# A language-model tower on one core: the router's logits taken with other products, W2 loaded with the second slab's rows, and filler products for TensorE in the last turn and in the router

**Profile.** How to read it: one execution, slowest core, us unless ns; L and a number is a source line. 1 busy time by engine, 2 the same in 40 slices (tenths; PEclk the granted TensorE clock), 3 DMA queues, 4 the chain that set the end, 5 groups by cost and what they waited for, 6 DMA issues and landing times.

```text
span 515.6 us, 23404 instructions
## 1 busy us (share of the span) xinstructions
PE 439.6 (85%) x10719; PEld 361.2 (70%) x10719; DVE 296.6 (58%) x657; ACT 208.1 (40%) x447; POOL 167.1 (32%) x153
## 2 busy tenths in 40 slices
PE   1578999989999799999999999996765569999992
PEld 1457768768777576877777787785653559999991
DVE  4556677487589238758947946925434414444341
ACT  1364564574375146537538535602112012222220
POOL 4723433153142305314233412503000054554421
PEclk9986899999999779999999999967766579999997
DMA  7300000000004700000000000000101567887720
GB/s 251 102 20 2 3 4 5 4 4 4 25 5 153 302 3 4 24 25 5 23 26 4 24 25 4 25 23 4 46 22 43 163 201 210 255 247 216 255 73 31
DMA packets 14703, 36.89 MB, mean 72 GB/s; under 512 B 2154, under 2 KB 7150, under 8 KB 14478
## 3 DMA queue, kind: packets, MB, share of 16 engines
q1 hardware_dynamic: 10862, 24.24, 14.5%
q0 software_dynamic: 3744, 11.15, 7.0%
HBM read 28.18 MB, written 7.21 MB: 69 GB/s over the span
## 4 chain that ended last, share of the span: by engine, by line
PE 67%; DVE 21%; ACT 4%; DMA 3%; issue 3%; POOL 0%; DVEq 0%; ACTq 0%; POOLq 0%
PE ps L1240 8%; PE ps L1250 8%; DVE arena L542 6%; PE ps L835 6%; PE ps L842 6%; PE ps L954 3%; PE ps L847 2%; PE ps L1094 2%; PE ps L1204 2%; PE ps L854 2%; PE ps L1219 1%; PE ps L894 1%; PE ps L929 1%; DVE arena L569 1%; PE ps L934 1%
## 5 line engine op out<-in xcount | busy, mean ns | idle before, releaser
L542 DVE SCALAR_TENSOR_TENSOR arena<-arena 128x256 f32<-128x256 f32 x96 | 58.4, 658 | 5.5 <-PE ps L894 4.5
L317 POOL DMA_INDIRECT arena<-kept,arena x23 | 22.1, 961 | 83.1 <-DVE arena L795 53.9
L1240 PEld LDWEIGHTS ps<-arena 128*128 128x128 f32 x368 | 46.1, 197 | 4.0 <-issue 2.8
L1240 PE MATMUL ps<-arena 128*128 128x128 f32 x368 | 46.6, 281 | 2.2 <-ACT arena L497 2.2
L1250 PE MATMUL ps<-arena 128*128 x184 | 43.6, 379 | 0.0
L835 PE MATMUL ps<-arena 128*128 128x256 f32 x128 | 37.3, 443 | 2.6 <-DVE arena L542 2.6
L497 ACT COPY arena<-ps 128x256 f32<-128x256 f32 x23 | 8.5, 371 | 71.4 <-PE ps L1229 71.4
L1250 PEld LDWEIGHTS ps<-arena 128*128 128x128 f32 x184 | 33.1, 190 | 4.0 <-issue 0.2
L842 PE MATMUL ps<-arena 128*128 128x256 f32 x128 | 35.0, 420 | 0.0
L835 PEld LDWEIGHTS ps<-arena 128*128 128x128 f32 x128 | 26.9, 220 | 8.2 <-issue 3.1
L285 POOL TENSOR_TENSOR arena<-arena 128x512 f32<-128x512 f32 x8 | 8.3, 1042 | 70.0 <-ACT arena L377 70.0
(11 more groups left out here) (276 smaller groups left out, 1070.3 us busy)
## 6 DMA issues: line engine op xcount, KB each, us to landing
arena<-W SPq DMA_DIRECT2D x23, 514.0 KB, 4.6
kept<-arena SPq DMA_DIRECT2D x16, 256.0 KB, 2.5
arena<-W SPq DMA_DIRECT2D x8, 512.0 KB, 7.1
arena<-W SPq DMA_DIRECT2D x4, 256.0 KB, 4.6
arena<-b SPq DMA_DIRECT2D x1, 1024.0 KB, 11.9
arena<-consts SPq DMA_DIRECT2D x1, 822.0 KB, 4.9
arena<-kept,arena POOLq DMA_INDIRECT x23, 3.9
out<-arena POOLq DMA_INDIRECT x23, 4.4
```

The costliest lines, as they stand in the source:

```text
L317: pool.indirect_dma_start(out=x_s[q % XB].rearrange("p w x -> p (w x)"), out_offset=None, in_=kept[:, :], in_offset=bass.IndirectOffsetOnA ...
L542: last = V.scalar_tensor_tensor(out=mix[j % 3][:, p, :], in0=xx[:, p].rearrange("p b t -> p (b t)"), scalar=mixed_by[MIXES[j]][:, p:p + 1] ...
L1240: last = mm(ps[:, 2 + b, m * 128:(m + 1) * 128], W1_s[q % WB][:, p * HID + m * 128:p * HID + (m + 1) * 128], x_sT[b][:, p, :], start=p == ...
```

**Old kernel.**

- median of the runs shown: 515.95 us
- the profiled execution: 517.4 us
- its span, first to last instruction: 515.6 us
- mean granted clock of TensorE, 1.0 is 2.4 GHz: 0.904
- PE busy: 439.6 us, 85%
- DVE (VectorE) busy: 296.6 us, 58%
- ACT (ScalarE) busy: 208.1 us, 40%
- POOL (GpSimd) busy: 167.1 us, 32%
- chain that ended last: PE 67%, DVE 21%, ACT 4%, DMA 3%, issue 3%

**Computes.**

```python
h = take(weight.T, tokens) + bias
h = h + attn(layernorm(h))      # time mix with a recurrent state, below
h = h + ffn(layernorm(h))       # each token goes to one of 8 experts
```

```python
S = S * w + (S @ a)[..., None] * b + v[..., None] * k
y = S @ r
```

```python
logits = (x @ w_red) @ (wg / norm(wg)).T          # 8 experts
scores, idx = softmax(logits).max(1), logits.argmax(1)
o = (gelu(x @ W1[idx] + b1[idx]) @ W2[idx] + b2[idx]) * scores
```

**Change tried.** The x half of the logits is no longer a step of its own. `P.lv` multiplies xT with `wl` as the weights (eight columns of the array, beside the 32 of v1) and so gets the logits of a slab with the expert in the partition; ScalarE copies them to `low_x`, `P.rt` transposes them back, and ScalarE scales them there. The z half becomes eight more columns of Wo: `wo_sb` holds Wo and `wz` side by side, and `O.out` makes 264 columns per tile, in two banks, 6 and 7, or 2 and 3 for the last two slabs. zT of those two slabs goes to bank 0. The semaphores `lx_ok` and `lz_ps` go.

SP issues W2 and b2 when the second slab's rows are there, ahead of `keep(0)`. In the last turn 21 unit products (the identity times ln_w, 256 columns, into bank 1, read by nobody) stand between the steps, as `U.` with their number, and eight more behind the one-hot products. `N.xn` of slab 6 stands behind `O.sq` of slab 7. The wait for the last output writes stands on SP instead of GpSimd.

```diff
 ORDER = ...
-... P.v:1 R.X:1 Q.X1:0 P.lv:1 ...
+... P.v:1 Q.X1:0 P.lv:1 ...
-LAST = """Q.X0:7 O.red:6 O.yn:6 Q.T0:7 N.st:5 Q.X1:7 N.rs:5 N.lm:5 Q.T1:7 O.zT:6 N.xn:5 Q.X2:7 Q.T2:7 Q.W0:7 O.out:6 O.add:6 Q.X3:7 N.st:6 Q.T3:7 N.rs:6 N.lm:6
-N.xn:6 Q.A0:7 R.M:5 Q.S0:7 Q.W1:7 R.M:6 Q.A1:7 Q.S1:7 O.sq:7 O.red:7 O.yn:7 O.zT:7 O.out:7 R.M:7 O.add:7 N.st:7 N.rs:7 N.lm:7 N.xn:7""".split()
+LAST = """Q.X0:7 U.1a:7 O.red:6 O.yn:6 Q.T0:7 U.2b:7 N.st:5 Q.X1:7 U.1c:7 N.rs:5 N.lm:5 Q.T1:7 U.1d:7 O.zT:6 N.xn:5 Q.X2:7 U.1e:7 Q.T2:7 U.2f:7 Q.W0:7 O.out:6 O.add:6 Q.X3:7 U.1g:7 N.st:6
+Q.T3:7 U.1h:7 N.rs:6 N.lm:6 Q.A0:7 R.M:5 U.1i:7 Q.S0:7 U.1j:7 Q.W1:7 R.M:6 U.1k:7 Q.A1:7 U.1l:7 Q.S1:7 U.5m:7 O.sq:7 N.xn:6 O.red:7 O.yn:7 O.zT:7 U.1n:7 O.out:7 U.1o:7 R.M:7 O.add:7
+N.st:7 N.rs:7 N.lm:7 N.xn:7""".split()
...
-            keep(0)
+            sp.wait_ge(s["rows_in1"], 16 * CH)
             for e in range(E):
                 sp.dma_start(W2_sb[:, e * HC * C:(e + 1) * HC * C], W2[e]).then_inc(s["w2_in"], 16)
             sp.dma_start(b2_sb, b2[:, :]).then_inc(s["b2_in"], 16)
-            for i in range(1, SLABS):
+            for i in range(SLABS):
                 keep(i)
...
                 elif step == "P.lv":                     # ScalarE
                     act.wait_ge(s["lv_ps"], n)
+                    A.copy(low_x[32:32 + E, :], ps[32:32 + E, 0, 0:NT])
                     A.copy(low_v[0:32, :], ps[0:32, 0, 0:NT]).then_inc(s["lv_ok"], 1)
-                    for c in range(CH):
-                        last = A.activation(from_x[:, i * CH + c, :], ps[:, 0, C + c * E:C + (c + 1) * E], ACT.Identity, scale=std1[...])
-                    last.then_inc(s["lx_ok"], 1)
...
                 elif step == "P.rt":                     # ScalarE
                     act.wait_ge(s["rt_ps"], n)
                     after(act, "rtv_ok", i)
+                    for c in range(CH):
+                        A.activation(from_x[:, i * CH + c, :], ps[:, 1, 16 + c * E:16 + (c + 1) * E], ACT.Identity, scale=std1[...])
                     A.copy(rt, ps[:, 1, 0:UN]).then_inc(s["rt_ok"], 1)
...
                 elif step == "O.out":                    # VectorE
-                    dve.wait_ge(s["lx_ok"], n)
-                    dve.wait_ge(s["lz_ps"], n)
-                    V.tensor_tensor(logits[:, rows, :], ps[:, 6, C:C + CH * E]..., from_x[:, rows, :], ALU.add)...
+                    at = 2 if i >= SLABS - 2 else 6
+                    dve.wait_ge(s["rt_ok"], n)
+                    dve.wait_ge(s["o_ps"], n)
+                    V.tensor_tensor(logits[:, rows, :], ps[:, at:at + CH, C:C + E], from_x[:, rows, :], ALU.add)...
...
+            def unit(n):
+                pe.wait_ge(s["tokb_ok"], SLABS)
+                for _ in range(n):
+                    mul(ps[:, 1, 0:C], ident, ln_w, start=True, stop=True)
...
-                elif step == "R.X":                      # PE
...
-                    for c in range(CH):
-                        for p in range(2):
-                            mul(ps[:, 0, C + c * E:C + (c + 1) * E], xT[:, p, c + 1, :], wl[:, p, :], start=p == 0, stop=p == 1)
-                elif step == "P.lv":
+                elif step == "P.lv":
...
                     for kt in range(2):
-                        last = mul(ps[0:32, 0, 0:NT], v1_sb[:, kt, :], mix[2][:, kt, :], ...)
+                        mul(ps[0:32, 0, 0:NT], v1_sb[:, kt, :], mix[2][:, kt, :], ...)
+                        last = mul(ps[32:32 + E, 0, 0:NT], wl[:, kt, :], xT[:, kt, 1:CH + 1, :]..., ...)
...
                 elif step == "P.rt":                     # PE
                     pe.wait_ge(s["rk_ok"], n)
                     for c in range(CH):
+                        nc.tensor.transpose(ps[:, 1, 16 + c * E:16 + (c + 1) * E], low_x[32:32 + E, c * 128:(c + 1) * 128], ident[32:32 + E, 32:32 + E])
+                    for c in range(CH):
...
+                elif step[:2] == "U.":
+                    unit(int(step[2]))
                 elif step == "O.out":                    # PE
-                    if i == SLABS - 2:
-                        pe.wait_ge(s["t_ok"], 4 * SLABS - 1)
-                    else:
-                        after(pe, "s_ok0", i + 2, 1 * SLABS)
+                    if i < SLABS - 2:
+                        after(pe, "s_ok0", i + 2)
+                    if i == SLABS - 1:
+                        pe.wait_ge(s["slab_ok"], i)
                     pe.wait_ge(s["zT_ok"], n)
-                    after(pe, "logits_ok", i)
                     for c in range(CH):
-                        for p in range(2):
-                            last = mul(ps[:, 6, C + c * E:C + (c + 1) * E], zT[:, p, c * 128:(c + 1) * 128], wz[:, p, :], ...)
-                    last.then_inc(s["lz_ps"], 1)
-                    by_token(w_sb["o"], zT, 3 if i == SLABS - 2 else 7).then_inc(s["o_ps"], 1)
+                        for kt in range(2):
+                            last = mul(ps[:, at + c, 0:C + E], zT[:, kt, c * 128:(c + 1) * 128], wo_sb[:, kt, :], ...)
+                    last.then_inc(s["o_ps"], 1)
...
             mm(ps[:, 4, 128:256], ones_sb, ...).then_inc(s["route_ps"], 1)
+            unit(8)
             pe.wait_ge(s["wanted_ok"], 1)
```

More of the change, by code:

```diff
@@ L118, in build @@
         bias_rows = carve(C)
-        w_sb = {k: carve(2, C) for k in "rkvo"}
+        w_sb = {k: carve(2, C) for k in "rkv"}
+        wo_sb = carve(2, C + E)
         w1_sb, a1_sb, v1_sb, g1_sb = carve(2, 64), carve(2, 64), carve(2, 32), carve(2, 128)
@@ L146, in build @@
         attn_end = at[0]
-        woT, wz = carve(2, 2, 128), carve(2, E)
-        from_x, std1 = carve(TILES, E), carve(TILES)
+        woT = carve(2, 2, 128)
+        from_x, std1, low_x = carve(TILES, E), carve(TILES), carve(NT)
         W2_sb = carve(E * HC * C)
@@ L262, in _ @@
                 load_w(q)
+            for b in range(2):
+                sp.wait_ge(s[f"o_out{b}"], 16 * ((SORTED + 1 - b) // 2))
         @block.gpsimd
@@ L332, in _ @@
                                         in_=o_s[q % 2], in_offset=None).then_inc(s[f"o_out{q % 2}"], 16)
-            for b in range(2):
-                pool.wait_ge(s[f"o_out{b}"], 16 * ((SORTED + 1 - b) // 2))
         @block.scalar
@@ L479, in emit @@
                     act.wait_ge(s["fold_ps"], 5)
[L480 removed]
+                    A.copy(wo_sb[:, :, C:C + E], ps[:, 6, 0:2 * E].rearrange("p (a e) -> p a e", a=2)).then_inc(s["fold_ok"], 1)
                 elif step == "O.zT":
                     act.wait_ge(s["zT_ps"], n)
[L483 removed]
+                    A.copy(flat(zT), ps[:, 0 if i >= SLABS - 2 else 7, :]).then_inc(s["zT_ok"], 1)
             for step, i in turns():
@@ L679, in emit @@
                     rows = slice(i * CH, (i + 1) * CH)
-                    dve.wait_ge(s["lx_ok"], n)
-                    dve.wait_ge(s["lz_ps"], n)
-                    V.tensor_tensor(logits[:, rows, :], ps[:, 6, C:C + CH * E].rearrange("p (t e) -> p t e", e=E), from_x[:, rows, :], ALU.add).then_inc(s["logits_ok"], 1)
+                    at = 2 if i >= SLABS - 2 else 6
+                    dve.wait_ge(s["rt_ok"], n)
+                    dve.wait_ge(s["o_ps"], n)
+                    V.tensor_tensor(logits[:, rows, :], ps[:, at:at + CH, C:C + E], from_x[:, rows, :], ALU.add).then_inc(s["logits_ok"], 1)
                 elif step == "O.add":
@@ L685, in emit @@
                     dve.wait_ge(s["o_ps"], n)
-                    rows = res[:, i * CH:(i + 1) * CH, :].rearrange("p t c -> p (t c)")
-                    V.tensor_tensor(rows, ps[:, 3 if i == SLABS - 2 else 7, :], rows, ALU.add).then_inc(s["slab_ok"], 1)
+                    at = 2 if i >= SLABS - 2 else 6
+                    rows = res[:, i * CH:(i + 1) * CH, :]
+                    V.tensor_tensor(rows, ps[:, at:at + CH, 0:C], rows, ALU.add).then_inc(s["slab_ok"], 1)
                 elif step == "N.st":
@@ L861, in emit @@
                     pe.wait_ge(s["xn_ok"], n)
-                    after(pe, "lx_ok", i)
+                    after(pe, "lv_ok", i)
                     for p in range(2):
@@ L887, in emit @@
                     after(pe, "g_ok", i)
-                    after(pe, "lx_ok", i)
-                    for c in range(CH):
-                        for p in range(2):
-                            mul(ps[:, 0, C + c * E:C + (c + 1) * E], xT[:, p, c + 1, :], wl[:, p, :], start=p == 0, stop=p == 1)
-                elif step == "P.lv":
                     for kt in range(2):
-                        last = mul(ps[0:32, 0, 0:NT], v1_sb[:, kt, :], mix[2][:, kt, :], start=kt == 0, stop=kt == 1)
+                        mul(ps[0:32, 0, 0:NT], v1_sb[:, kt, :], mix[2][:, kt, :], start=kt == 0, stop=kt == 1)
+                        last = mul(ps[32:32 + E, 0, 0:NT], wl[:, kt, :], xT[:, kt, 1:CH + 1, :].rearrange("p c t -> p (c t)"), start=kt == 0, stop=kt == 1)
                     last.then_inc(s["lv_ps"], 1)
@@ L1187, in emit @@
                         for kt in range(2):
```

(2 more changed lines are left out.)

18 lines of the change are left out of this document (9 added, 9 removed).

**Predicted.** TensorE was taken to set the pace in the turns. The terms -8.9 - 5.25 + 2.4 - 6.35 - 6.6 = -24.7 took the profiled 517.4 us to 492.7; the median, 1.45 lower, gave 491, range 482 to 503.

**Outcome.** Faster: a run takes 4.5% less time than it did.

The changed kernel takes 495.26 us (median of 4, 490.47 to 496.7), the kernel before beside it 518.45 (513.99 to 521.0): the ratio is 0.9545, interval 0.9442 to 0.9649. The prediction said 491 against 515.95, between 482 and 503. The profiled execution took 496.7 us.

A forecast was written before the change was run, and what follows sets the result against it.

The forecast's parts named there:

- W2 earlier, -8.9: Long turn of 49.56 us: issuing W2 early makes it a plain turn, 8.9 us less, with nothing lost in the prologue.
- The z half, -0.93 a turn: Line 1204 (0.99 us) goes and the output product grows by 0.06: 0.93 us less in each of turns 1 to 5.
- The x half, -0.75 + 0.3 a turn: Step R.X leaves the chain, 0.75 us less in turns 0 to 6; two transposes in P.rt add 0.3 each turn.
- VectorE gains more than PE: Rival, 8%: both of PE's waits for VectorE, in Q.X3 and Q.T3, vanish, 5.6 us, giving 485 us.
- the slower rival: Rival, 4%: waits for VectorE at Q.X3 and Q.T3 make the clock fall in every turn, giving 523 us.
- the 0.9: Wait in us at Q.X3 and Q.T3 from which the clock would fall, taken from a fall in turn 6.
- a clock under 1.00 in plain turns: Sign named in advance that would show the prediction wrong; plain turns were expected near 39.2 us.
- The last turn, -6.6: Five terms for the last turn; units holding the clock give -6.2 and cost 2.1; ends -8.7 and +1.1.
- most stand where PE waits anyway: Last turn: most of the 21 unit products fill PE's waits; those that do not cost 4.5 × 0.46 = 2.1 us.
- The other terms of this turn: Last turn: slab 6's normalization moved, -1.9 and +0.35; line 1204 gone, -0.93 and -1.74; R.M later, +1.3 us.
- Router and end, 0: From O.add on: VectorE sets the time and the clock falls again; the last wait's move counts 0.
- The start, 0: Prologue: ScalarE sets the pace, so the x half gains nothing; W2's holes do not come back there (bound 3.5 us).

The follow-up runs named there:

- the first run without units: The changed kernel without its 21 unit products in the last turn and the 8 in the router: 491.67 us.
- the end filled: The changed kernel with nine unit products (was five) behind Q.S1, 20 (was 8) behind the one-hot products, 9 more behind the lists' product: 489.73 us.
- the second run without units: The changed kernel without any unit product, on the same chip as the changed kernel: 496.31 us, ratio 0.9539.
- its control: The changed kernel itself, unaltered, run again on the same chip: 494.67 us, ratio 0.955 to the kernel before.

**Why the prediction was right, point by point.**

- **W2 earlier, -8.9**: right, -9.2 alone. The start hides it. By the page of the Trainium skill that the prediction weighed (Runtime: NRT & Kernel Launch, "Instruction fetch mechanics") the term would be near 0; with W2's transfers beside a turn there are holes of 1.7 us, without them none over 0.5 from the second turn on. A plain turn of the kernel before has about ten instruction packets and no such hole, so there the page's "mostly hidden" holds. Beside W2 the next packet comes 7.5 and 6.5 us after the last, and the two holes end 1.4 us after it: by these times it is the fetch that W2 holds up.
- **The z half, -0.93 a turn**: right, -0.84.
- **The x half, -0.75 + 0.3 a turn**: mis-sized, -1.3 to -2.1 where neither the clock nor a hole interferes. The rival "VectorE gains more than PE", which had 8%, is what happens where the clock holds: two of three mixes that met a product of GpSimd now miss it. The sentence that VectorE "starts 0.75 earlier too" left out with what it then no longer collides.
- **The clock in the turns**: the slower rival's mechanism came, at a third of its price. Three full turns of six have a fall, at 3 us each, not six at 4.5, and after waits of 0.28 and 0.34 us (one with a hole of 0.51), far below the 0.9 that was named as the point from which it decides. That point did not follow from the rows either: the longest wait in the earlier trace rows, 1.1 us, lies in the first full turn of the kernel before, which kept its 1.00. By its own sign, "a clock under 1.00 in plain turns", the prediction was wrong here. The gain of the x half and these falls cancel: the six full turns gave -11.9 together, W2's among them, where the sum has -16.4.
- **The last turn, -6.6**: wrong in size, -2.5. The clock did hold, as forecast. But the step "most stand where PE waits anyway" failed: 6.7 us of units stand on the chain, not 2.1. What they replace differs by execution. Between the first run without units and the end filled, PE's other products in the chain shrink by 7.5 us and VectorE's share by 2.6, and the units add 7.4. Between the second run without units and its control, PE's other products shrink by 0.4 and VectorE's share by 7.9, and the units add 7.8. In the turn's length the units give 2.2 us, not 4.1. The other terms of this turn, -2.9 together, did not show by themselves: without units the turn is only 0.6 to 1.4 us shorter than before. From the A0 product on it is 2.3 to 2.9 shorter, where the terms of that part give -2.0; but up to A0 it is 1.0 to 2.4 longer, with slab 6's output product at half clock (3.3 to 3.9 us; before 2.0, and 1.1 for line 1204). Nor is a full clock all: the run with large products in the turns has no low clock in its last turn, and it takes 39.4.
- **Router and end, 0**: right in sum by two misses. The wait on SyncE gives 1.6 us, and the first experts' products ran longer at half clock, up to 405.0: 1.8 us more from the first W1 product to the last scatter (92.9 against 91.1), as in all five executions with these units.
- **The start, 0**: -3.7 here, but 75.0 to 81.1 us in other executions of kernels whose start is not filled, and 78.7 in the second profile of this very kernel. It belongs to the execution, not to the change.

The total was near since the largest term, W2, was right. That the rest left only 4 us was luck: the six turns and the last turn each missed by some 4 us one way, and the start of this execution made up 3.5 of them.

**What to carry to other kernels.**

When a short product leaves the chain, ask not only what PE saves but what the engine behind it then no longer meets: here the same step, 0.8 us earlier, missed GpSimd's product and took half the time. Filler products cost what they hold of the chain; read each one's place there at full clock, where the waits of the slow clock are gone, and look at what the clock does behind them. They paid best where nothing but the clock was at stake: the router became 3 us shorter in all four executions with 20 of them, against 2.2 in the last turn, most of which was lost again behind the router. A kernel whose clock falls by chance is judged by stages without a fall.
